# Two 16-head attentions: both score shifts ahead of VectorE's update of x, the normalisation behind it

### What is the reference?

```python
x = x + jnp.tanh(g_xattn[2]) * _L2_xattn_ref(_layernorm(x, axis=-1), ctx_1024, mask, ...)
# inside, 16 heads of 16 columns:
scores = jnp.einsum('bhqd,bhkd->bhqk', q, k) / jnp.sqrt(jnp.float32(hd))
scores = scores + attn_mask
w = jax.nn.softmax(scores, axis=-1)
out = jnp.einsum('bhqk,bhkd->bhqd', w, v)
return out.transpose(0, 2, 1, 3).reshape(b, tq, d) @ Wo.T
```

### What does the change do?

It reorders one list, VectorE's in `stage_mha`: `norm` of tile t+4 goes from behind `scale_o` to behind `update`, and `shift(1)` of tile t+2 from behind `update` to ahead of it. No part changes its tile, and the other engines' lists stay.

```diff
-                unrolled(T, [(scale_o, 0), (norm, 4), (context, 4), (masked_scores, 2), (shift(0), 2), (update, 0), (shift(1), 2), (out_bias, 2)])
+                unrolled(T, [(scale_o, 0), (context, 4), (masked_scores, 2), (shift(0), 2), (shift(1), 2), (update, 0), (norm, 4), (out_bias, 2)])
```

### Where does the old version spend its time?

One profiled execution on the slowest core, in us unless ns is written; L12 is line 12 of the kernel. 1 busy time (PEld: TensorE's weight loads), 2 busy tenths in 40 slices (PEclk: granted clock), 3 DMA queues, 4 the chain that ended last, 5 costly groups with the idle time before them and its releaser, 6 DMA issues. The chain is left out here.

```text
span 2068.7 us, 30765 instructions
## 1 busy us (share of the span) xinstructions
PE 1712.2 (83%) x10297; PEld 1303.7 (63%) x10297; DVE 1161.0 (56%) x2517; ACT 888.3 (43%) x1828; POOL 328.1 (16%) x362
## 2 busy tenths in 40 slices
PE   6788478888669997888889839999972898969998
PEld 4444234555457665567778729999972787755446
DVE  4544546776435546878888572322226888861115
ACT  2222356766343220245555235555543555533222
POOL 1000000000000000411010044555544111101110
PEclk9988789999889999989999659999995999998999
DMA  4000100000300000000000751222234000010002
GB/s 140 1 0 0 41 0 1 1 1 1 109 0 1 1 1 8 4 25 1 1 1 1 252 206 61 72 72 71 73 102 138 1 2 1 1 44 0 0 0 82
DMA packets 63457, 78.53 MB, mean 38 GB/s; under 512 B 13999, under 2 KB 53194, under 8 KB 62935
## 3 DMA queue, kind: packets, MB, share of 16 engines
q1 hardware_dynamic: 47399, 49.24, 7.3%
q0 software_dynamic: 7584, 20.72, 3.0%
q10 hardware_dynamic: 8336, 6.77, 1.0%
HBM read 57.96 MB, written 18.74 MB: 37 GB/s over the span
## 5 line engine op out<-in xcount | busy, mean ns | idle before, releaser
L2596 PEld LDWEIGHTS moe_bank<-moe_xt,moe_w1e 128*128 128x128 f32 x1264 | 156.6, 195 | 5.9 <-DVE moe_xt L2454 1.9
L2596 PE MATMUL moe_bank<-moe_xt,moe_w1e 128*128 128x128 f32 x1264 | 157.5, 279 | 1.1 <-DVE moe_xt L2454 1.1
L2606 PE MATMUL moe_bank<-moe_w,moe_xin 128*128 x632 | 149.5, 380 | 0.0
L2657 ACT ACTIVATE moe_xin<-moe_bank,moe_b 128x128 f32<-128x128 f32 x316 | 90.3, 368 | 127.2 <-PE moe_bank L2596 127.2
L356 PE MATMUL l0f_hb<-l0f_xt,l0f_w 128*128 128x512 f32 x256 | 123.5, 613 | 5.6 <-DVE l0f_a L287 3.8
L935 POOL TENSOR_TENSOR all_x<-all_x,l1f_bias 128x256 f32 x32 | 23.1, 726 | 648.0 <-DVE l1f_xn L170 648.0
L2606 PEld LDWEIGHTS moe_bank<-moe_w,moe_xin 128*128 128x128 f32 x632 | 114.2, 191 | 12.3
L175 DVE BATCH_NORM_STATS2 all_stats<-all_x 128x6 f32<-128x256 f32 (+1 forms) x256 | 105.7, 423 | 15.4 <-DMA all_x<-in_x 3.0
L2463 DVE TENSOR_TENSOR moe_y<-moe_bank,moe_b2r 128x256 f32<-128x256 f32 x79 | 33.5, 424 | 118.9 <-PE moe_bank L2606 118.9
L2523 POOL DMA_INDIRECT moe_results<-moe_y,moe_row x79 | 78.1, 988 | 127.0 <-DVE moe_y L2463 123.7
L2454 DVE COPY moe_xt<-moe_bank 128x256 f32<-128x256 f32 x79 | 33.5, 425 | 108.6 <-PE moe_bank L2584 108.6
(11 more groups left out here) (457 smaller groups left out, 3874.1 us busy)
## 6 DMA issues: line engine op xcount, KB each, us to landing
moe_w<-in_L_ffn_W SPq DMA_DIRECT2D x32, 512.0 KB
moe_w<-moe_results SPq DMA_DIRECT2D x16, 512.0 KB, 8.8
all_x<-in_x SPq DMA_DIRECT2D x4, 1024.0 KB, 13.6
out_x<-all_x SPq DMA_DIRECT2D x8, 512.0 KB, 2.9
l0f_w<-in_L_ffn_w_T SPq DMA_DIRECT2D x2, 1024.0 KB
moe_inputs<-moe_xin ACTq DMA_DIRECT2D x16, 128.0 KB, 5.9
moe_inputs<-moe_w1e ACTq DMA_DIRECT2D x16, 128.0 KB, 5.2
moe_b2r<-in_L_ffn_b SPq DMA_DIRECT2D x1, 2048.0 KB, 11.8
```

Of the source, the lines that this page charges most:

```text
L2596: ins = nc.tensor.matmul(out, w1e[:, at:at + P], xt[:, u, c * P:(c + 1) * P], start=(c == 0), stop=(c == DC - 1))
L2606: ins = nc.tensor.matmul(bank[4 + u][:, 0:D], ht[:, u, c * P:(c + 1) * P], w2[:, ds(e * (HC * D) + c * D, D)], start=(c == 0), stop=(c == ...
L2657: ins = nc.scalar.activation(ht[:, u, m * P:(m + 1) * P], bank[1 + u][:, m * P:(m + 1) * P], ACT.Gelu, bias=b1[:, ds(e * HC + m, 1)])
```

### How fast was the old version?

| | |
|---|---|
| time, median of 3 runs | 2068.53 us (2066.6 to 2069.14) |
| profiled execution, its own time | 2070.44 us |
| profiled execution, span | 2068.7 us |
| TensorE matmul busy | 1712.2 us (83%) |
| VectorE busy | 1161.0 us (56%) |
| ScalarE busy | 888.3 us (43%) |
| GpSimd busy | 328.1 us (16%) |
| mean granted TensorE clock | 0.913 of full speed |
| l2x, first to last update of x | starts at 913.8 to 1149.8 us |
| l3x, first to last update of x | starts at 1616.3 to 1850.2 us |

### Faster or slower?

Change in run time: +5.8%.

| | before | after |
|---|---|---|
| time, median of 4 runs each | 2068.69 us | 2188.70 us (2186.24 to 2189.99) |
| ratio after to before | | 1.0581, 95% interval 1.0562 to 1.0599 |
| profiled span | 2068.7 us | 2188.3 us |
| mean granted TensorE clock, whole kernel | 0.913 | 0.899 |
| l2x, first to last reciprocal | 237.9 us | 304.6 us |

The change made the kernel 120 us slower. The two attentions together grew by 66.6 + 56.5 = 123 us, so no loss outside them has to be explained.

What follows compares the result with a forecast made beforehand. The prediction took the two attentions to be bound by a loop through one PSUM bank, which VectorE's update empties for TensorE's value matmuls: 60 turns x 1.42 us = 85 us on 2068.5 gives about 2154 us, range 2138 to 2172 us.

Steps and rivals of the forecast that it cites:

- The loop and the sign: In both 16-head attentions, a 7.12 us loop through one PSUM bank: value matmuls wait for VectorE's update; slower 0.96.
- The way it named to a faster time: In the attentions, copies of transposed probabilities hold the value matmuls, hiding the later update: 36 us less, 2032 us; faster 0.02.
- The size of the delay: In each attention turn, the update ends about 1.53 us later and the value matmuls start about 1.42 us later.
- The value matmuls last as long as before: In each attention turn, TensorE's 20 value matmuls start later but keep their length, so the turn becomes about 8.5 us.
- The normalisation gives little back: In each attention turn, taking the normalisation away from the front of VectorE's step gives back at most about 0.1 us.

### Why the prediction had the right sign and too small a size

**The main cause.** The kernel went from 2068.7 to 2188.7 us because VectorE's second shift (reduction and subtraction, 1.6 us) now stands ahead of the update that frees the PSUM bank for TensorE's next value matmuls. With that one move alone the kernel took 2225 us. The loss has two parts. The later update lengthens each ordinary turn, counted from VectorE's reciprocal for one tile to that for the next, from 7.11 to 8.65 us. And TensorE now waits 1.3 us for the update in each turn, where on ordinary turns it had not waited for it; in 29 of 62 turns the granted clock was then below 0.9, at half speed for part of the turn, and most of these took 10.3 us. With the wait filled by unused matmuls, three such turns were left.

**The sum.**

| part | from | us |
|---|---|---|
| later update | 60 turns x 1.54 us | +92 |
| normalisation moved to the end | alone, 2055.5 against 2069.4 us | -14 |
| granted clock | 2188.7, and 2151.2 with four unused matmuls a step in the wait | +37 |
| sum, against 120 measured | | +115 |

The 5 us left over are not resolved; the parts need not add up exactly, since the clock also falls after the longer waits at batch boundaries (every eighth tile) in the kernel before.

**The loop and the sign.** This step held. The prediction said that the update holds the value matmuls, so a second shift in front of it is paid in full, where it had been free. TensorE's waits for the update in the third layer's attention rose from 6 (8.6 us) to 30 (43.5 us). The way it named to a faster time, that copies of the probabilities hold these matmuls, fell: their idle time ends with the update. It named no way to a larger loss.

**The size of the delay: close.** It put the delay at 1.53 us of second shift less about 0.1 us given back by the normalisation, 1.42 us a turn. At full clock a turn grew by 1.54 us: the update started 1.53 us later behind the reciprocal. On ordinary turns the normalisation gave nothing back: the masked scores start 1.05 us after the reciprocal, 1.06 us before the change, since they wait for the score matmuls either way.

**"The value matmuls last as long as before": the step that failed.** The prediction took the 2.52 us from a trace in which TensorE hardly waited and carried it into a turn in which TensorE waits 1.3 us for the update. At full clock the matmuls lasted about that long (2.59 us), but in about half of the turns part of the work ran at half clock; in one turn these matmuls took 3.75 us at a mean granted clock of 0.66. The prediction had put this term at nothing. It is worth 37 us, by the run that filled the wait with unused matmuls: mean clock of the two attentions from 0.89 and 0.94 to 0.99, time from 2188.7 to 2151.2 us. Why the same wait left the clock alone in the other turns, the runs do not show.

The kernel's own trace before held the warning: in a turn at a batch boundary of the third layer's attention TensorE waited 2.32 us for the update, and the same 20 matmuls took 4.00 us. The windows view has that set, up to the next reciprocal, at a mean granted clock of 0.64 (the third number from the end):

```profile
945.24:949.28 4.04, 4.04 (x22) 4.04 (x23) 1.91 (x3) 1.08 (x2) 0.00 (x0) 0.64 0.01 4
```

The Trainium skill, "TensorE: Matmul & The Clock Gate", section "A second HAM failure mode: psum-queue depth-cycling", describes such a case in another kernel: TensorE idles briefly and often between groups of matmuls as it cycles through PSUM banks, its clock swings between the two levels, and throughput falls. The trace agrees in the brief waits, one of 1.3 us in each turn, and in the swings between 1.00 and 0.50; here the wait is for a single bank that VectorE empties.

**"The normalisation gives little back": wrong for the boundary steps.** The prediction looked only at an ordinary turn. Moved alone to the end of VectorE's step, the normalisation made the kernel 14 us faster. It releases GpSimd's addition of the output bias, and behind that the key blocks of the next batch. With the move these no longer run beside VectorE's operations ahead of the update: the copies that lay out the next batch's values take 1.50 us for two instead of 2.04, and a subtraction of the row maximum takes 0.80 us instead of 1.56. This error pulled the other way and hid part of the first: with the clock held by unused matmuls, the changed kernel takes 2151 us, next to the 2154 predicted, but by luck, as two errors nearly cancel (92 - 14 us against 85).

### What carries over to other kernels?

An in-order engine's list is to be read from the resource that it frees: what another engine waits for goes ahead of what nobody waits for, and an operation that was free in a shadow costs its full time in front. When a change makes TensorE wait, its matmul times from a busy trace may no longer hold; look in the trace before for matmuls that follow a similar wait, at any batch boundary, and price the change at their granted clock. And look at what else the moved operation releases: a semaphore that starts GpSimd work moves that work too.

### What did the runs show of the hardware?

More work on TensorE made the kernel faster: four matmuls a step, whose result nobody reads, brought the granted clock of the attentions from 0.89 and 0.94 to 0.99 and the time from 2188.7 to 2151.2 us.

VectorE was slower beside GpSimd only in some pairs of operations. The copies that lay out the values (two operands in SBUF) took 2.04 us for two beside GpSimd's addition of the bias and 1.50 us without it; the addition took 1.22 us beside them and 0.73 us otherwise. One subtraction of the row maximum (also two SBUF operands) took 1.56 us beside GpSimd's key blocks, where it takes 0.80 us alone; the key blocks took 2.40 us for two there, and as long beside the masked addition. The masked addition, with one operand in PSUM, took 1.51 us for two beside the same GpSimd addition, as long as without it. The two rows of that last pair, and the slowed subtraction below them, from the timeline of the kernel before, first step of l2x:

```profile
910.05 1.51 DVE L2001 TENSOR_TENSOR l2x_pr<-l2x_score,l2x_mask_t 128x616 f32<-128x616 f32 x2
910.11 0.73 POOL L2053 TENSOR_TENSOR all_x<-all_x,l2x_brow 128x256 f32<-128x256 f32 x1 [4.89 <-DVE l2x_xn L170]
910.79 2.40 POOL L1928 TENSOR_TENSOR l2x_kbd<-l2x_kt,l2x_hm 128x616 f32<-128x616 f32 x2
...
912.29 1.56 DVE L2012 TENSOR_TENSOR l2x_pr<-l2x_pr,l2x_mx 128x616 f32<-128x616 f32 x1
```

The Trainium skill, "GPSIMD Engine Reference", section "8. Key points", says that GpSimd shares its SBUF interfaces with VectorE and contends with VectorE instructions that have two SBUF inputs. The trace agrees for VectorE in these three pairs.
